# The opening stage of an adaLN block with linear attention and a mixture of experts, put into another order

## The chip, the cores and the metric

The kernel runs on one core of one Trainium2 chip. The metric is the device time of one execution in microseconds (us), as the median of several runs. A profile of one further execution gives the time of each instruction on each engine: TensorE (PE, with weight loads as PEld), VectorE (DVE), ScalarE (ACT), GpSimd (POOL) and the queue of SyncE (SP), which issues most DMAs.

## What is computed

The input `x` has 2 batches of 1024 tokens with 512 features (float32). A conditioning vector `c` (2 x 512) and a matrix `wmod` (512 x 3072) give six modulation rows per batch.

```python
mod = (_silu(L0_c) @ L0_wmod).reshape(L0_c.shape[0], 6, 1, -1)
sa, ca, ga, sb, cb, gb = (mod[:, 0], mod[:, 1], mod[:, 2], mod[:, 3], mod[:, 4], mod[:, 5])
ga = (2 * (ga >= 0) - 1) * jnp.maximum(jnp.abs(ga), 0.25)
gb = (2 * (gb >= 0) - 1) * jnp.maximum(jnp.abs(gb), 0.25)
h = _layernorm(x, axis=-1) * (1 + ca) + sa
x = x + ga * _L0_attn_ref(h, ..., L0_attn_Wq, L0_attn_Wk, L0_attn_Wv, L0_attn_Wo)
h = _layernorm(x, axis=-1) * (1 + cb) + sb
x = x + gb * _L0_ffn_ref(h, ...)
```

The attention is linear, with 16 heads of 32: `q` and `k` pass through `elu(x) + 1`, the products `kv` are summed over all tokens of a batch, and the rows are divided by `q` times the sum of `k`. The second half is a mixture of 32 experts, of which each token uses four, and one shared expert. So `sa` and `ca` are needed before the first projection; `ga`, `sb`, `cb` and `gb` only when the attention of a whole batch is summed up.

## The kernel before

Each engine has its own instruction stream, written out by hand; semaphores order the streams. Tokens are handled in 16 tiles of 128 (`NT`), four tiles to a group (`GT`, `NG` = 4 groups), features in four chunks of 128 (`C`).

The stages are: the **opening** (loads, modulation rows, norms of group 0, weights of the attention split into a high and a low part); the **attention loop** over groups `g` and tiles `j`, with products k, v and q per tile (lines 807 to 833); the attention output with the second norm and the router; the shared expert; the experts; and the sum of their rows.

**Loads.** SP issues all loads in the order of lines 296 to 312: `c`, the modulation parts SA and CA (1 MB each), group 0 of `x` (1 MB), GA, SB, the weight `wk`, CB, GB, `wv`, `wq`, groups 1 and 2 of `x`, `wo`, group 3 of `x`, and two small ones. The six parts lie in `w_big`, where the high parts of the attention's weights are written later, so ACT's `split_att` (543) waits for the product that read a part.

**Modulation.** `modulation` (782) multiplies `silu(c)`, two stationary columns, with 512 columns of one part, in four steps over the features, through the numbered products of `product` (752), which share two PSUM banks with everything else that is numbered. PE does SA and CA, transposes their rows into columns (792), does GA and SB, transposes `x` of group 0 (`x_transposes`, 777), then CB and GB. DVE takes each product out with `mod_row` (1062): one copy, or five linked steps for the two gates.

**Spreading.** The four late parts are needed as rows on all 128 partitions (`modrow`). `spread` (801) multiplies a two-row selector by a modulation row, once for each of the first eight tiles, after that tile's q product; `mod_spread` on DVE (1118) copies the result.

**Norms and h.** `norms` (1044) on DVE takes statistics of four tiles, lets ACT take the square root (`std`, 525) and writes `xn`. PE transposes `xn` by chunks. ACT's `h_high` (532) applies the modulation columns and writes the high part; DVE's `h_low` (1124) computes the same value again and writes the remainder. `split_att` (ACT 543, DVE 1134) does the same for the weights: the k product waits for WK's split, v for WV's, q for WQ's. The k and v products use h as stationary operand, q the weight. Each float32 product of the loop is three matmuls (748 to 750).

**Order on DVE.** `modcol` (1087), norms of group 0, GA and SB rows, four `h_low`, the CB row, split WK, the GB row, split WV, split WQ, then the loop: `feature` (1093) takes the exponential that ACT made (`exps`, 554) and writes k or q. At `g == 0, j == 0` DVE does the norms of group 1, from which PE transposes at j = 1.

```python
            for m in range(C):
                h_low(0, m)
            mod_row(CB)
            split_att(WK)
            mod_row(GB)
            split_att(WV)
            split_att(WQ)
```

Of the kernel before, what the change touches and what calls it, by code (L numbers as in the profile page):

```python
# [12 lines left out]
F32 = mybir.dt.float32  # L13
# [36 lines left out]
ROWS = (GA, SB, CB, GB)  # L50


def layer(nc, x, wq, wk, wv, wo, router, bias, gate, up, down, sgate, sup, sdown, c, wmod, out):
    with ExitStack() as ctx:
        place = {}

        def sb(name, shape, dt=F32):
            place[name] = nc.sbuf_base
            return ctx.enter_context(nc.sbuf_tensor(name, shape, dt))
# [5 lines left out]
        def sem(name):  # L65
            return ctx.enter_context(nc.semaphore(name))
# [3 lines left out]
        y_dram = nc.dram_tensor("expert_rows", [TOK * K, D], F32).ap()  # L70

# [16 lines left out]
        c_silu = sb("c_silu", [P, C, B])  # L88
# [59 lines left out]
        modr = {part_: row for part_, row in zip((SA, CA, GA, SB, CB, GB), (  # L148
            scratch[0:B, 4 * D:5 * D], scratch[0:B, 5 * D:6 * D], work[0:B, 6 * D:7 * D], work[0:B, 7 * D:8 * D],
            scratch[0:B, 4 * D:5 * D], scratch[0:B, 5 * D:6 * D]))}  # L150
        of_batch = top[0:B, 0:B * P].rearrange("p (b n) -> p b n", b=B)
# [3 lines left out]
        wm = w_big[:, :].rearrange("p (a c n) -> p a c n", a=6, c=C)  # L155
# [45 lines left out]
        silu_c, modr_ready, mod_col_done, mod_col_ready = (sem(n) for n in ("silu_c", "modr_ready", "mod_col_done", "mod_col_ready"))  # L201
# [35 lines left out]
        for part_ in range(6):  # L237
            number["mod", part_] = len(number)
        for g in range(NG):
            for j in range(GT):  # L240
                number["k", g, j] = len(number)
                number["q", g, j] = len(number)
                if GT * g + j < B * len(ROWS):
                    number["spread", GT * g + j] = len(number)
# [37 lines left out]
        def _(sp):  # L282
# [10 lines left out]
            def load_mod(part_):  # L293
                sp.dma_start(wm[:, part_, :, :], wm_v[:, part_, :, :]).then_inc(wmod_loaded[part_], 16)
# [12 lines left out]
            load_x(1)  # L307
            load_x(2)
            load_att(WO, wo)
            load_x(3)  # L310
# [68 lines left out]
        def _(pool):  # L379
# [11 lines left out]
            pool.memset(vbuf[:, :, :, P:], 1.0).then_inc(consts, 1)  # L391
            link(pool.memset(ident[:, :], 0.0))
# [36 lines left out]

            for i in range(2, NT + 2):  # L430
# [90 lines left out]
        def _(sc):  # L521
            sc.wait_ge(c_loaded, 16)
            sc.activation(c_silu[:, :, :], c_t[:, :, :], ACT.Silu).then_inc(silu_c, 1)
# [19 lines left out]
            def split_att(n):  # L543

                if n == WK:
                    sc.wait_ge(mod_col_ready, 1)
                elif n == WO:
                    sc.wait_ge(prod_done, number["q", NG - 1, GT - 1] + 1)
                else:
                    sc.wait_ge(prod_done, number["mod", (SA, GA, SB)[n]] + 1)  # L550
                sc.wait_ge(att_loaded[n], 16)
                sc.activation(att_hi[n][:, :, :], w_att[:, n, :, :], ACT.Copy).then_inc(att_split, 1)
# [14 lines left out]
            for n in (WK, WV, WQ):  # L567
                split_att(n)
# [168 lines left out]
        def _(pe):  # L737
            pe.wait_ge(consts, 11)
# [13 lines left out]
            def product(key, steps, width=P):  # L752
                n = number[key]
                if n >= 2:
                    pe.wait_ge(prod_read, n - 1)
                for s, operands in enumerate(steps):
                    out, first, last = ps[0:width, 2 + n % 2, :], s == 0, s == len(steps) - 1
# [24 lines left out]
            def modulation(part_):  # L782
                pe.wait_ge(wmod_loaded[part_], 16)
                product(("mod", part_), [(c_silu[:, kc, :], wm[:, part_, kc, :]) for kc in range(C)], width=B)

            pe.wait_ge(silu_c, 1)
            modulation(SA)
            modulation(CA)

            pe.wait_ge(modr_ready, CA + 1)  # L790
            for m in range(2 * C):
                mm = pe.transpose(ps[:, 4, B * m:B * (m + 1)], modr[m // C][:, m % C * P:(m % C + 1) * P], ident[0:B, 0:B])
            mm.then_inc(mod_col_done, 1)
            modulation(GA)
            modulation(SB)
            for m in range(C):
                x_transposes(0, m)
            modulation(CB)
            modulation(GB)

            def spread(n):

                r, b = divmod(n, B)
                pe.wait_ge(modr_ready, ROWS[r] + 1)
                product(("spread", n), [(of_batch[:, b, :], modr[ROWS[r]])])

            for g in range(NG):
                hi, lo = hT_hi[g % 2], hT_lo[g % 2]
                pe.wait_ge(tr_read, tnum["x", g, C - 1] + 1)
                for j in range(GT):  # L810
# [3 lines left out]
                    product(("k", g, j), [(hi[:, kc, cols], lo[:, kc, cols], wk_hi[:, kc, :], att_lo[:, WK, kc, :]) for kc in range(C)])  # L814
# [13 lines left out]
                    if ("spread", n) in number:  # L828
                        spread(n)
# [204 lines left out]
        def _(ve):  # L1034
# [23 lines left out]
            ve.wait_ge(consts, 11)  # L1058
            def bank(n):
                return ps[:, 2 + n % 2, :]  # L1060

            def mod_row(part_):

                n = number["mod", part_]
                dst, src = modr[part_], bank(n)[0:B, :]
                ve.wait_ge(prod_done, n + 1)
                if part_ in (GA, GB):

                    g2, size = tr[0:B, 0, :], tr[0:B, 1, :]
                    link(ve.tensor_copy(dst, src))  # L1070
                    link(ve.tensor_scalar(g2, dst, 0.0, 2.0, ALU.is_ge, ALU.mult),
                         ve.scalar_tensor_tensor(out=size, in0=dst, scalar=-1.0, in1=dst, op0=ALU.mult, op1=ALU.max))
                    link(ve.tensor_scalar(size, size, 0.25, None, ALU.max))
                    link(ve.scalar_tensor_tensor(out=dst, in0=g2, scalar=-1.0, in1=size, op0=ALU.add, op1=ALU.mult))
                else:
                    link(ve.tensor_scalar(dst, src, 1.0 if part_ in (CA, CB) else 0.0, None, ALU.add))
                ve.sem_inc(prod_read, 1)
                ve.sem_inc(modr_ready, 1)
# [3 lines left out]
            for b in range(B):  # L1082
                ve.tensor_copy(of_batch[:, b, :], ident[0:B, b:b + 1].to_broadcast([B, P]))
            mod_row(SA)
            mod_row(CA)
            ve.wait_ge(mod_col_done, 1)
            ve.tensor_copy(modcol[:, :, :], ps[:, 4, 0:2 * C * B].rearrange("p (m b) -> p m b", b=B)).then_inc(mod_col_ready, 1)
            ve.wait_ge(x_loaded[0], 16)
            norms(0, range(0, GT))
            mod_row(GA)  # L1090
            mod_row(SB)
# [17 lines left out]
            def batch_kv(b):  # L1109

                ve.wait_ge(kv_step, (b + 1) * (T // P))
                for h in range(C):
# [5 lines left out]
            def mod_spread(t):  # L1118
                r, b = divmod(t, B)
                n = number["spread", t]  # L1120
                ve.wait_ge(prod_done, n + 1)
                ve.tensor_copy(modrow[:, b, r, :], bank(n)).then_inc(prod_read, 1)
# [23 lines left out]
            for m in range(C):  # L1146
                h_low(0, m)
            mod_row(CB)
            split_att(WK)
            mod_row(GB)  # L1150
            split_att(WV)
            split_att(WQ)
            for g in range(NG):
                for j in range(GT):
# [11 lines left out]
                    if ("spread", GT * g + j) in number:  # L1166
                        mod_spread(GT * g + j)
# [62 lines left out]

            for i in range(NT + 2):
# [304 lines left out]
```

## Time and profile before

| what | us |
|---|---|
| median of 3 runs | 970.8 |
| lowest and highest run | 967.77 and 973.15 |
| span of the profiled execution, first to last instruction | 969.0 |
| PE busy in it | 790.5 |
| DVE busy | 625.0 |
| ACT busy | 359.2 |
| POOL busy | 403.1 |

For the profiled execution the span is the time that is listed; it lies between the lowest and the highest run and 1.8 us under the median. Busy time is an average over stages with different limits; the opening and the attention loop, to 206 us, are the stages that the change touches.

### The profile page before, as it was taken

The page shows a single profiled execution, that of the slowest core. Times are in us where ns is not written, and L with a number is a line of the kernel's source. Part 1 is how long each engine was busy: PE and PEld are TensorE (multiplying, and loading weights), DVE is VectorE, ACT ScalarE, POOL GpSimd, SP SyncE. Part 2 cuts the span into 40 slices and gives each one's busy share as a digit, 9 for nine tenths or more (in the row PEclk, how much of TensorE's full clock was granted, in tenths as well). Part 3 has the DMA queues.
Part 4 walks back from the last instruction along what each step waited for, and adds up shares of the span by engine and source line. Part 5 has one row for each costly group of instructions (what it writes and reads, how often), then busy time and mean ns, then how long its engine had stood idle before and what let it go on. Part 6 is the DMA issues. An engine that isn't in the chain of part 4 may idle for free.

```text
span 969.0 us, 15373 instructions
## 1 busy us (share of the span) xinstructions
PE 790.5 (82%) x3612; PEld 587.4 (61%) x3614; DVE 625.0 (65%) x1058; ACT 359.2 (37%) x559; POOL 403.1 (42%) x449
## 2 busy tenths in 40 slices
PE   6699999989895789788899978999999899992000
PEld 1377788878662334364777766877887777881000
DVE  3855454247776636878676667676867577653996
ACT  1433223122243341102455656555656455541000
POOL 1000000003756135410466665666666566662565
PEclk9899999999998799898999998999999999997555
DMA  9600000040114100000256565655746566424883
GB/s 341 270 0 1 1 1 1 1 195 1 44 45 165 52 0 1 0 14 20 77 206 219 206 242 199 210 209 202 261 171 235 196 238 216 171 84 191 283 282 126
DMA packets 40172, 130.23 MB, mean 134 GB/s; under 512 B 6281, under 2 KB 6409, under 8 KB 37584
## 3 DMA queue, kind: packets, MB, share of 16 engines
q1 hardware_dynamic: 27264, 91.85, 25.8%
q0 software_dynamic: 12880, 38.03, 11.9%
q8 instruction: 15, 0.25, 0.1%
q14 instruction: 13, 0.11, 0.0%
HBM read 104.68 MB, written 29.36 MB: 138 GB/s over the span
## 4 chain that ended last, share of the span: by engine, by line
PE 47%; DVE 17%; issue 12%; DMA 10%; POOL 9%; ACT 3%; POOLq 1%; DVEq 1%; ACTq 0%; SPq 0%
PE ps L748 10%; PE ps L750 10%; PE ps L749 10%; PE ps L761 8%; DMA work<-h_rows,stage 7%; DVE w_qh L1495 5%; PE ps L892 2%; DVE work L1353 2%; PE ps L927 2%; POOL stage L483 2%; POOL expert_rows L485 2%; POOL stage L457 2%; POOL work L459 1%; PE ps L773 1%; PE ps L743 1%
## 5 line engine op out<-in xcount | busy, mean ns | idle before, releaser
L748 PE MATMUL ps<-hi_ring,xgT_hi 128*128 x320 | 134.1, 419 | 9.8 <-DVE w_big L1405 7.0
L459 POOL DMA_INDIRECT work<-h_rows,stage x81 | 103.9, 1283 | 64.5 <-POOL stage L457 47.9
L750 PE MATMUL ps<-hi_ring,xgT_lo 128*128 x320 | 127.1, 397 | 0.0
L749 PE MATMUL ps<-w_big,xgT_hi 128*128 x320 | 126.5, 395 | 0.0
L1405 DVE TENSOR_TENSOR w_big<-w_big,hi_ring (+1 forms) x64 | 112.4, 1762 | 5.1 <-issue 5.1
L485 POOL DMA_INDIRECT expert_rows<-work,stage x80 | 82.6, 1032 | 75.7 <-POOL stage L483 66.6
L413 POOL TENSOR_TENSOR xs<-xs,scratch 128x512 f32<-128x512 f32 x12 | 15.7, 1315 | 234.8 <-DVEq L1265 234.8
L667 ACT ACTIVATE hi_ring<-w_big (+1 forms) x64 | 94.7, 1484 | 15.2 <-issue 9.4
L748 PEld LDWEIGHTS ps<-hi_ring,xgT_hi 128*128 128x128 f32 x320 | 61.2, 191 | 20.8 <-issue 10.9
L1398 DVE TENSOR_TENSOR xgT_lo<-ps,xgT_hi 128x512 fp32r<-128x512 f32 x81 | 56.0, 691 | 24.8 <-ACT xgT_hi L663 20.0
L750 PEld LDWEIGHTS ps<-hi_ring,xgT_lo 128*128 128x128 f32 x320 | 61.1, 191 | 13.5
L749 PEld LDWEIGHTS ps<-w_big,xgT_hi 128*128 128x128 f32 x320 | 61.3, 192 | 10.2 <-issue 0.2
L748 PE MATMUL ps<-hi_ring,actT_hi 128*128 x160 | 63.3, 396 | 2.2 <-DVE actT_lo L1450 2.1
L1442 DVE TENSOR_SCALAR work<-ps 128x512 f32<-128x512 f32 x80 | 55.3, 691 | 14.9 <-PE ps L750 6.4
L709 ACT ACTIVATE work<-work 128x256 f32<-128x256 f32 x80 | 32.9, 411 | 85.1 <-DVE work L1442 85.1
L1446 DVE TENSOR_TENSOR work<-work 128x256 f32<-128x256 f32 x80 | 34.0, 425 | 46.5 <-ACT work L709 46.5
L1495 DVE SCALAR_TENSOR_TENSOR w_qh<-w_qh,pk 128x512 f32<-128x512 f32 x48 | 59.5, 1239 | 7.0 <-DVE w_qh L1492 0.2
L927 PE MATMUL ps<-ident,work 128*128 128x128 f32 x324 | 50.5, 279 | 15.9 <-DMA work<-h_rows,stage 15.7
L1099 DVE TENSOR_SCALAR scratch<-scratch 128x512 f32<-128x512 f32 x32 | 13.6, 426 | 76.6 <-ACT scratch L560 76.6
L750 PE MATMUL ps<-hi_ring,actT_lo 128*128 x160 | 62.6, 391 | 0.0
L749 PE MATMUL ps<-w_big,actT_hi 128*128 x160 | 62.5, 391 | 0.0
L1450 DVE TENSOR_TENSOR actT_lo<-ps,actT_hi 128x256 fp32r<-128x256 f32 x80 | 33.7, 421 | 43.5 <-ACT actT_hi L699 43.3
(224 smaller groups left out, 1713.4 us busy)
## 6 DMA issues: line engine op xcount, KB each, us to landing
w_big<-in_gate_dram SPq DMA_DIRECT2D x32, 512.0 KB, 3.5
w_big<-in_up_dram SPq DMA_DIRECT2D x32, 512.0 KB, 4.6
w_big<-in_down_dram SPq DMA_DIRECT2D x32, 512.0 KB, 6.0
w_qh<-expert_rows SPq DMA_DIRECT2D x16, 1024.0 KB, 5.0
w_big<-in_wmod_dram SPq DMA_DIRECT2D x6, 1024.0 KB, 12.8
xs<-in_x_dram SPq DMA_DIRECT2D x4, 1024.0 KB, 15.1
h_rows<-work SPq DMA_DIRECT2D x4, 1024.0 KB, 4.3
out_dram<-xs SPq DMA_DIRECT2D x16, 256.0 KB, 2.2
```

The source lines that it names most:

```text
L459: pool.indirect_dma_start(out=xg[:, par, :], out_offset=None, in_=h2_dram, in_offset=bass.IndirectOffsetOnAxis(ap=stage[:, par, 0:1], axis ...
L485: pool.indirect_dma_start(out=y_dram, out_offset=bass.IndirectOffsetOnAxis(ap=stage[:, par, 1:2], axis=0), in_=ye[:, par, :], in_offset=No ...
L667: sc.activation(hi_ring[:, bass.ds(base + at, n)], w_big[:, bass.ds(base + at, n)], ACT.Copy)\
L748: pe.matmul(out, hi, w_hi, start=first, stop=False)
L749: pe.matmul(out, hi, w_lo, start=False, stop=False)
L750: return pe.matmul(out, lo, w_hi, start=False, stop=last)
L761: mm = pe.matmul(out, *operands, start=first, stop=last)
L927: mm = pe.transpose(ps[:, par, m * P:(m + 1) * P], xg[:, par, m * P:(m + 1) * P], ident[:, :])
L1398: ve.tensor_tensor(xgT_lo[:, par, :], ps[:, par, :], xgT_hi[:, par, :].bitcast(F32), ALU.subtract).then_inc(xgT_ready, 1)
L1405: ve.tensor_tensor(w.bitcast(F32R), w, hi_ring[:, bass.ds(base + at, n)].bitcast(F32), ALU.subtract).then_inc(w_ready, 1)
L1442: ve.tensor_scalar(guc[:, par, :], ps[:, 2 + par, :], -ALPHA, ALPHA, ALU.max, ALU.min).then_inc(guc_ready, 1)
L1495: ins = ve.scalar_tensor_tensor(out=rows[:, 0, :], in0=rows[:, k, :], scalar=weight(k), in1=rows[:, 0, :], op0=ALU.mult, op1=ALU.add)
```

## The change

- **Loads.** `x` of group 0 comes first, then SA, CA, WK, WV, WQ, group 1 of `x`, then the four late parts, WO, group 2 of `x` and the small loads. Group 3 of `x` is loaded after the late products are done, since CB now lies in its place. SA and CA lie elsewhere in `w_big`, the other late parts in the later columns of `qh`, so that the attention's weights wait for no modulation product.
- **Products.** `silu(c)` is padded with zeros to 32 columns. Each part's product writes its own 32 partitions of one PSUM bank, that is, its own column group of the array; the parts alternate inside each step over the features. SA and CA are done first, the four late parts in one block after the q product of the fourth tile.
- **Columns.** DVE copies both rows at once, PE transposes them in four instructions, DVE makes `modcol` with two. PE transposes two chunks of `x` ahead of that.
- **Norms first.** DVE does the norms of group 0 before the modulation columns. ACT calls Sqrt and Exp once on a small tile ahead of their first use. ACT splits WK before the `h_high` of group 0.
- **Chunk by chunk.** The first k product waits for each chunk of h by itself. DVE splits WK after the first `h_low`.
- **Rows.** `mod_rows` on DVE finishes all four late rows in five steps after the fourth tile's features; SP stores them to DRAM and loads them back, broadcast to 128 partitions, one DMA for each batch. The eight spreads on PE, their copies on DVE and their numbers in `product` are gone. DVE waits for the store before it writes `kvx`, and DVE and POOL wait for the loads before the attention output.

```diff
-ROWS = (GA, SB, CB, GB)
+ROWS = (GA, GB, SB, CB)
+Q = 32
...
+        mod_in = scratch[0:2 * Q, 4 * D:5 * D]
+        mod_rest = scratch[:, 5 * D:6 * D]
+        c_silu = top[:, 0:C * Q].rearrange("p (c q) -> p c q", c=C)
...
-        wm = w_big[:, :].rearrange("p (a c n) -> p a c n", a=6, c=C)
+        wm = {SA: w_big[:, CB * PART:(CB + 1) * PART].rearrange("p (c n) -> p c n", c=C),
+              CA: w_big[:, GB * PART:(GB + 1) * PART].rearrange("p (c n) -> p c n", c=C),
+              GA: qh[:, :, GC:2 * GC], GB: qh[:, :, 2 * GC:3 * GC], SB: qh[:, :, 3 * GC:4 * GC],
+              CB: xs[:, NT - GT:NT, :]}
...
             sp.dma_start(c_t[:, :, :], c).then_inc(c_loaded, 16)
+            load_x(0)
             load_mod(SA)
             load_mod(CA)
-            load_x(0)
-            load_mod(GA)
-            load_mod(SB)
             load_att(WK, wk)
-            load_mod(CB)
-            load_mod(GB)
             load_att(WV, wv)
             load_att(WQ, wq)
             load_x(1)
+            for part_ in ROWS:
+                load_mod(part_)
+            load_att(WO, wo)
             load_x(2)
...
+            sp.wait_ge(mod_rest_done, 1)
+            load_x(3)
+            sp.wait_ge(mod_rest_ready, 1)
+            sp.dma_start(mod_dram.rearrange("r b d -> (r b) d"), mod_rest).then_inc(mod_stored, 16)
+            sp.wait_ge(mod_stored, 16)
+            for b in range(B):
+                sp.dma_start(modrow[:, b, :, :], mod_dram[:, b, :].partition_broadcast(P)).then_inc(modrow_loaded, 16)
...
-            sc.wait_ge(consts, 11)
+            sc.wait_ge(consts, 12)
+            sc.activation(first_use[:, 0:1], eps_col[:, :], ACT.Sqrt)
             std(0)
+            sc.activation(first_use[:, 1:2], eps_col[:, :], ACT.Exp)
+            split_att(WK)
             sc.wait_ge(mod_col_ready, 1)
...
+            def modulation(parts_, done):
+                for part_ in parts_:
+                    pe.wait_ge(wmod_loaded[part_], 16)
+                for kc in range(C):
+                    for q, part_ in enumerate(parts_):
+                        mm = pe.matmul(ps[q * Q:(q + 1) * Q, 5, :], c_silu[:, kc, :], wm[part_][:, kc, :],
+                                       start=(kc == 0), stop=(kc == C - 1))
+                mm.then_inc(done, 1)
...
             pe.wait_ge(silu_c, 1)
+            modulation((SA, CA), mod_in_done)
+            for m in range(2):
+                x_transposes(0, m)
+            pe.wait_ge(mod_in_ready, 1)
+            for m in range(C):
+                mm = pe.transpose(ps[:, 4, 2 * Q * m:2 * Q * (m + 1)], mod_in[:, m * P:(m + 1) * P], ident[0:2 * Q, 0:2 * Q])
             mm.then_inc(mod_col_done, 1)
+            for m in range(2, C):
                 x_transposes(0, m)
...
-                    if ("spread", n) in number:
-                        spread(n)
+                    if n == GT - 1:
+                        modulation(ROWS, mod_rest_done)
...
+            def mod_rows():
...
+                ve.wait_ge(mod_rest_done, 1)
+                link(ve.tensor_copy(mod_rest, ps[:, 5, :]))
+                link(ve.tensor_scalar(g2, gates, 0.0, 2.0, ALU.is_ge, ALU.mult),
+                     ve.scalar_tensor_tensor(out=size, in0=gates, scalar=-1.0, in1=gates, op0=ALU.mult, op1=ALU.max))
+                link(ve.tensor_scalar(size, size, 0.25, None, ALU.max),
+                     ve.tensor_scalar(plus, plus, 1.0, None, ALU.add))
+                link(ve.scalar_tensor_tensor(out=gates, in0=g2, scalar=-1.0, in1=size, op0=ALU.add, op1=ALU.mult))
+                ve.sem_inc(mod_rest_ready, 1)
...
-            for m in range(C):
+            h_low(0, 0)
+            split_att(WK)
+            for m in range(1, C):
                 h_low(0, m)
-            mod_row(CB)
-            split_att(WK)
-            mod_row(GB)
             split_att(WV)
             split_att(WQ)
```

## Rows read from the trace of the kernel before

**Rows 1.** The page's head.

```profile
span 969.0 us, 15373 instructions
```

**Rows 2.** Windows view: length, busy time by engine (PE, PEld, DVE, ACT, POOL), clock, DMA.

```profile
45.42:60.32 14.90, 13.98 (x51) 10.41 (x52) 10.77 (x21) 4.66 (x6) 0.00 (x0) 0.89 0.01 1
60.32:206.00 145.68, 145.68 (x702) 117.35 (x701) 63.67 (x122) 40.49 (x63) 0.00 (x0) 1.00 0.00 1
```

**Rows 3.** Waits of PE up to 51 us: total, times, longest.

```profile
PE ps L748 <- DVE att_lo L1137: 2.6, 1, 2.6
```

**Rows 4.** Chain that ended last, to 120 us: start, us, what.

```profile
1.22 5.37 DMA w_big<-in_wmod_dram
6.72 8.65 PE ps L761 x16
...
64.11 1.05 PE ps L761 x2
```

**Rows 5.** Timeline of SP's queue: start, us, what.

```profile
2.24 0.51 SPq L288 DMA_DIRECT2D xs<-in_x_dram  x1
```

**Rows 6.** DMA view, that issue alone: size, us to landing.

```profile
xs<-in_x_dram SPq DMA_DIRECT2D x1, 1024.0 KB, 9.8
```

**Rows 7.** Timeline of DVE: start, us, what, idle before it.

```profile
11.96 0.68 DVE L1076 TENSOR_SCALAR scratch<-ps 2x512 f32<-2x512 f32 x1 [7.72 <-PE ps L761]
...
17.07 2.46 DVE L1046 BATCH_NORM_STATS2 stats<-xs 128x6 f32<-128x512 f32 x4
...
21.86 1.91 DVE L1055 TENSOR_SCALAR work<-xs,meanvar,rstd 128x512 f32<-128x512 f32 x4
...
27.83 0.81 DVE L1129 TENSOR_SCALAR scratch<-ps,modcol 128x512 f32<-128x512 f32 x1 [0.32 <-DVE work L1076]
28.67 0.69 DVE L1131 TENSOR_TENSOR hT_lo<-scratch,hT_hi 128x512 fp32r<-128x512 f32 x1
...
43.08 2.29 DVE L1137 TENSOR_TENSOR att_lo<-w_qh,wv_hi 128x2048 fp32r<-128x2048 f32 x1 [0.25 <-DVE scratch L1074]
...
56.35 1.92 DVE L1055 TENSOR_SCALAR work<-xs,meanvar,rstd 128x512 f32<-128x512 f32 x4
```

**Rows 8.** Timeline of ACT.

```profile
20.02 1.28 ACT L530 ACT_TABLE_LOAD   x1 [17.39 <-DVE meanvar L1050]
...
32.02 0.78 ACT L540 ACTIVATE hT_hi<-ps,modcol 128x512 fp32r<-128x512 f32 x1 [0.68 <-PE ps L743]
...
34.50 1.90 ACT L552 ACTIVATE wv_hi<-w_qh 128x2048 fp32r<-128x2048 f32 x1
...
51.20 0.60 ACT L560 ACTIVATE scratch<-ps 128x512 f32<-128x512 f32 x1 [2.12 <-PE ps L750]
```

**Rows 9.** Line 761, modulation products: ns minimum, median, maximum, first and last start.

```profile
L761 PEld LDWEIGHTS ps<-w_big,c_silu x48: 80/85/127, 6.7 to 38.9; 128*2 128x2 f32 x48
L761 PE MATMUL ps<-w_big,c_silu x48: 591/592/1057, 6.7 to 39.3; 128*2 128x512 f32 x48
```

**Rows 10.** Timeline of PE.

```profile
16.28 0.65 PE L792 MATMUL ps<-ident,scratch 2*128 2x2 f32 x8 [0.93 <-DVEq L1078]
...
23.83 1.09 PE L743 MATMUL ps<-ident,work 128*128 128x128 f32 x8
...
30.87 1.12 PE L743 MATMUL ps<-ident,work 128*128 128x128 f32 x4 [0.34 <-DVE hT_lo L1131]
...
45.42 0.50 PE L748 MATMUL ps<-wv_hi,hT_hi 128*128 128x512 f32 x1 [2.58 <-DVE att_lo L1137]
...
48.28 0.39 PE L748 MATMUL ps<-hT_hi,wq_hi 128*128 128x512 f32 x1
...
51.09 1.12 PE L761 MATMUL ps<-work,top 2*128 2x512 f32 x2
...
60.32 0.60 PE L743 MATMUL ps<-ident,work 128*128 128x128 f32 x4
```

**Rows 11.** Windows view of PE alone: length, busy time, granted clock (1.00: 2.4 GHz), DMA.

```profile
56.00:58.00 2.00, 2.00 (x6) 0.55 0.00 0
```

More of the change, by code:

```diff
@@ L70, in layer @@
         y_dram = nc.dram_tensor("expert_rows", [TOK * K, D], F32).ap()
+        mod_dram = nc.dram_tensor("mod_rows", [4, Q, D], F32).ap()
         xs = sb("xs", [P, NT, D])
@@ L87, in layer @@
         c_t = sb("c_t", [P, C, B])
-        c_silu = sb("c_silu", [P, C, B])
+        first_use = sb("first_use", [P, 2])
         modcol = sb("modcol", [P, 2 * C, B])
@@ L200, in layer @@
         att_split, att_ready, hT_split, attnT_split = (sem(n) for n in ("att_split", "att_ready", "hT_split", "attnT_split"))
-        silu_c, modr_ready, mod_col_done, mod_col_ready = (sem(n) for n in ("silu_c", "modr_ready", "mod_col_done", "mod_col_ready"))
+        silu_c, mod_in_done, mod_in_ready = (sem(n) for n in ("silu_c", "mod_in_done", "mod_in_ready"))
+        mod_col_done, mod_col_ready = sem("mod_col_done"), sem("mod_col_ready")
+        mod_rest_done, mod_rest_ready, mod_stored, modrow_loaded = (
+            sem(n) for n in ("mod_rest_done", "mod_rest_ready", "mod_stored", "modrow_loaded"))
         dve_step = sem("dve_step")
@@ L236, in layer @@
         number = {}
-        for part_ in range(6):
-            number["mod", part_] = len(number)
         for g in range(NG):
@@ L391, in _ @@
             pool.memset(vbuf[:, :, :, P:], 1.0).then_inc(consts, 1)
+            pool.memset(c_silu[:, :, B:Q], 0.0).then_inc(consts, 1)
             link(pool.memset(ident[:, :], 0.0))
@@ L522, in _ @@
             sc.wait_ge(c_loaded, 16)
-            sc.activation(c_silu[:, :, :], c_t[:, :, :], ACT.Silu).then_inc(silu_c, 1)
+            sc.activation(c_silu[:, :, 0:B], c_t[:, :, :], ACT.Silu).then_inc(silu_c, 1)
             def std(n):
@@ L543, in split_att @@
             def split_att(n):
-                if n == WK:
-                    sc.wait_ge(mod_col_ready, 1)
-                elif n == WO:
+                if n == WO:
                     sc.wait_ge(prod_done, number["q", NG - 1, GT - 1] + 1)
-                else:
-                    sc.wait_ge(prod_done, number["mod", (SA, GA, SB)[n]] + 1)
                 sc.wait_ge(att_loaded[n], 16)
@@ L566, in _ @@
                 h_high(0, m)
-            for n in (WK, WV, WQ):
+            for n in (WV, WQ):
                 split_att(n)
@@ L750, in split_product, with product @@
                 return pe.matmul(out, lo, w_hi, start=False, stop=last)
-            def product(key, steps, width=P):
+            def product(key, steps, width=P, chunk_ready=None):
                 n = number[key]
@@ L756, in product @@
                 for s, operands in enumerate(steps):
+                    if chunk_ready is not None:
+                        pe.wait_ge(tr_read, chunk_ready + s + 1)
                     out, first, last = ps[0:width, 2 + n % 2, :], s == 0, s == len(steps) - 1
@@ L780, in x_transposes @@
                 transposes(tnum["x", g, m], [xn[:, j, m * P:(m + 1) * P] for j in range(GT)])
-            def modulation(part_):
-                pe.wait_ge(wmod_loaded[part_], 16)
-                product(("mod", part_), [(c_silu[:, kc, :], wm[:, part_, kc, :]) for kc in range(C)], width=B)
-            pe.wait_ge(silu_c, 1)
[L787 to L792, printed above, removed]
+            def modulation(parts_, done):
[6 more added lines that the diff above has]
+                mm.then_inc(done, 1)
+            pe.wait_ge(silu_c, 1)
+            modulation((SA, CA), mod_in_done)
[4 more added lines that the diff above has]
+                mm = pe.transpose(ps[:, 4, 2 * Q * m:2 * Q * (m + 1)], mod_in[:, m * P:(m + 1) * P], ident[0:2 * Q, 0:2 * Q])
             mm.then_inc(mod_col_done, 1)
-            modulation(GA)
-            modulation(SB)
-            for m in range(C):
+            for m in range(2, C):
                 x_transposes(0, m)
[L798 to L805, printed above, removed]
             for g in range(NG):
                 hi, lo = hT_hi[g % 2], hT_lo[g % 2]
-                pe.wait_ge(tr_read, tnum["x", g, C - 1] + 1)
+                if g:
+                    pe.wait_ge(tr_read, tnum["x", g, C - 1] + 1)
                 for j in range(GT):
@@ L813, in _ @@
                     pe.wait_ge(att_ready, WK + 1)
-                    product(("k", g, j), [(hi[:, kc, cols], lo[:, kc, cols], wk_hi[:, kc, :], att_lo[:, WK, kc, :]) for kc in range(C)])
+                    product(("k", g, j), [(hi[:, kc, cols], lo[:, kc, cols], wk_hi[:, kc, :], att_lo[:, WK, kc, :]) for kc in range(C)],
+                            chunk_ready=tnum["x", 0, 0] if n == 0 else None)
                     if n:
@@ L1056, in norms, with mod_columns @@
                                      ALU.subtract, ALU.mult).then_inc(xn_ready, 1)
-            ve.wait_ge(consts, 11)
+            ve.wait_ge(consts, 12)
             def bank(n):
                 return ps[:, 2 + n % 2, :]
[L1062 to L1078, printed above, removed]
+            def mod_columns():
+                ve.wait_ge(mod_in_done, 1)
+                ve.tensor_copy(mod_in, ps[0:2 * Q, 5, :]).then_inc(mod_in_ready, 1)
+                ve.wait_ge(mod_col_done, 1)
+                both = ps[:, 4, 0:2 * Q * C].rearrange("p (m a q) -> p a m q", m=C, a=2)
+                ve.tensor_copy(modcol[:, 0:C, :], both[:, 0, :, 0:B])
+                ve.tensor_scalar(modcol[:, C:2 * C, :], both[:, 1, :, 0:B], 1.0, None, ALU.add).then_inc(mod_col_ready, 1)
@@ new lines, in mod_rows @@
+            def mod_rows():
+                gates, plus = mod_rest[0:2 * Q, :], mod_rest[3 * Q:4 * Q, :]
+                g2, size = tr[0:2 * Q, 0, :], tr[0:2 * Q, 1, :]
+                ve.wait_ge(mod_rest_done, 1)
[6 more added lines that the diff above has]
+                ve.sem_inc(mod_rest_ready, 1)
@@ L1116, in batch_kv @@
                 ins.then_inc(kv_read, 1)
[L1118 to L1122, printed above, removed]
             def h_low(g, m):
@@ L1165, in _ @@
                         h_low(g + 1, 3)
-                    if ("spread", GT * g + j) in number:
-                        mod_spread(GT * g + j)
+                    if GT * g + j == GT - 1:
+                        mod_rows()
                     if g + 2 < NG and j == 3:
```

25 lines of the change are left out of this document (6 added, 19 removed).

## The prediction

> **What bounds the kernel now.** I read the page's head first: the span [rows 1] is the sum's base. Then the windows view, cut at two matmuls: the first v product of the attention loop (45.42) and the first transposes for token group 1 (60.32). From 60.32 to 206.00, where the loop ends, PE is busy for 145.68 of 145.68 us; between the two cuts for 13.98 of 14.90 [rows 2]. So in the loop a microsecond taken off PE's work, or off the time at which its stream starts, is a microsecond of the span; what follows hangs on the loop's end and only shifts. Before 45.42 it is different: PE idles, and the waits view names `att_lo` from DVE as the last thing it waited for [rows 3]. The chain shows that stretch as loads, then modulation products, then a DVE row of small steps [rows 4]. The opening is therefore read as a dependency chain, and the loop as PE work.
>
> **What the opening costs after the change.** Loads: `x` group 0 is now the first megabyte. Before, the first one took from 1.22 to 6.6 [rows 4], and the third landed at 2.24 + 9.8 = 12.0 [rows 5, 6]. That is 2.7 us apiece, with the order changed and the sizes not: x0 at 6.6, SA 9.3, CA 12.0, WK 14.7, WV 17.4, WQ 20.1, x1 22.8, the four late parts by 33.5. SP issues the same fourteen loads. Only the last, x3, is queued behind a wait.
>
> Norms of group 0: bn_stats to the last xn write took 17.07 to 23.77, 6.7 us [rows 7], of it 1.28 a table load on ACT [rows 8], which now runs ahead of the wait. So 6.6 + 5.4 = 12.0, hidden behind CA's landing.
>
> SA and CA products: they start at 12.0, where PE has idled as it had at 6.72. Sixteen passes (eight f32 products of two passes each) took 8.65 us there [rows 4]. The second eight took from DVE's copy of the first row at 11.96 to 15.37, 0.43 us each [rows 4, 7]; sixteen at that rate are 6.9, so 1.8 is the slow start.
>
> What no row shows is two column groups of the array at work together. The bounds: **below**, all groups at once, so that a pass costs 0.43 divided by the groups. **Above**, each pass runs to its end before the next group's begins: 0.59 for one alone and 0.085 for its weight load [rows 9], 0.68. I take neither. Each product comes as two passes on one group, and passes on one group follow at 0.43; in issue order only the second pass of a product can run beside the first pass of the next group's. So n products cost (n + 1) x 0.43: 3.9 for eight, plus 1.8, is 5.7. Products end at 17.7.
>
> A rule speaks on this. The Trainium skill, page "TensorE: Matmul & The Clock Gate", section "Part 3: Packing small matmuls", reports a speedup of 2.38 for three column groups with 512 moving columns. By it the late sixteen products would take 13.8 / 2.38 = 5.8 us at most instead of my 7.3, an estimate from that page's figure; no run here shows it yet.
>
> Then PE transposes two chunks of x (1.1) while DVE copies the products (0.68, as before) [rows 7, 10]. The four transposes of the modulation rows and the copies to `modcol` took 16.28 to 17.07 before [rows 7, 10]. I put 1.0, with two copies for one. `modcol` is ready at 17.7 + 2.1 = **19.8**.
>
> From there DVE and ACT set the pace. ACT's first h_high: 0.8 [rows 8]. On DVE one h_low is 27.83 to 29.36, 1.53; a weight split 2.3 [rows 7]. In the new order: 0.8 + h_low 0 (1.53) + split WK (2.3) + h_low 1 (1.53) is 6.2. Then PE's transposes of chunk 3, which wait for h_low 1, at the slow clock 1.12 [rows 10]; h_high 0.8; h_low 3 to 9.6. ACT splits WV (1.9) from 8.1, DVE's part follows from 10.0: v can start 12.3 after `modcol`, at **32.1** against 45.42. The new chunk waits of the first k product are hidden here, as PE waits for WV longer still. WK's ACT half is hidden behind the modulation.
>
> From v to the second cut: v takes 48.28 - 45.42 = 2.9, q 2.8 (to 51.1) [rows 10]. PE has been mostly idle from 19 to 32, so I charge v with another slow start. Its price: before, this stretch of 14.9 held v and q (5.7), k and v (5.6), a spread (1.05) and 0.92 idle [rows 2]; the other 1.6 is the half clock, 0.55 at 56 to 58 [rows 11]. So q ends at 32.1 + 5.7 + 1.6 = 39.4. The norms of group 1 finished at 58.27, 7.1 after q's exponential began at 51.20 [rows 7, 8]; with 0.1 before it, xn is ready at 46.6. PE has only k and v of the next tile until then (5.6) and waits 1.6, a wait that takes the place of the spread and of the short wait there before. The cut moves from 60.32 to 46.6: **-13.7**.
>
> **In the loop.** Seven more spreads go, of 1.05 each [rows 4]: -7.35. Their DVE copies go too, and hide. The four late products come in at the end of group 0: sixteen products, 17 x 0.43 = **+7.3**, all on PE's busy stretch. DVE's `mod_rows` behind them is five steps of no more than 0.69, 3.4. It holds up the norms of group 2 (5.4, with ACT's square root queued behind) and the next k feature (1.15): ready 9.9 after the products' end. PE needs that feature for the second k product of group 1, after two kv (1.1 each) and k, v, q (8.4): 10.6. Hidden by 0.7; each microsecond beyond it would count. The store and the two broadcast loads through DRAM are hidden by more than 100 us of loop before `modrow` is read, and by the wait for q's products which SP has next; POOL has nothing to do until then. The late x3 has most of four tiles (8.4 + 1.1 each) to land. `c_silu`'s memset on POOL ends long before 12.0.
>
> **Sum:** -13.7 - 7.35 + 7.3 = -13.7; 969.0 becomes 955.3. The profile lists the span, and the runs' median of 970.8 is 1.8 above it, so I forecast **957**.
>
> **Rivals.** With p the cost of a pass in the groups, the gain is about 24.9 - 48 p (sixteen passes at the start, 32 late); it is nothing at p = 0.52.
> 1. *No overlap: the groups change nothing* (p = 0.43). The start is 2.9 later (8.65 for 5.7), the late products cost 13.8. Gain 10.8 + 7.35 - 13.8 = 4.3: **966.5**. For it: every pass in this trace follows its predecessor at 0.43 or more. Against: none of them was in another column group.
> 2. *All groups at once.* SA and CA take 8 x 0.43 + 1.8 = 5.3, the late four 8 x 0.43 + 0.1 = 3.6: gain 14.1 + 7.35 - 3.6 = 17.9, **952.9**. For it: the groups write different partitions. Against: two passes per product in one queue. The Trainium skill's packing section quoted above describes such starts side by side.
> 3. *Draining between groups* (p = 0.68), the case of the other sign. The start costs 16 x 0.68 + 1.8 = 12.7, 7.0 more than I take; the late products 21.8. Gain 6.7 + 7.35 - 21.8 = -7.7: **978.5**. It decides from p = 0.52. For it: a pass by itself lasts 0.59, so waiting for its end is enough. Against: passes with unlike weights overlap their ends here. The Trainium skill, page "TensorEngine Tiling (Array Packing)", section "Key Properties", says that a change of the tiling mode drains the engine, a change of tile alone not; if it bears on each group, this is the time.
>
> **How the numbers follow.** Forecast 0.45, rival 1 0.27, rival 2 0.20, rival 3 0.08. Each case moves by 1.6 if a slow start of PE falls out or comes twice. The range goes from rival 2 with one fewer (951) to rival 1 with one more (968); that leaves out rival 3 and little else. A difference of 0.5%, 4.9 us, is about what a measurement can tell from none. Forecast and rival 2 are faster by more; rival 1's 4.3 is just inside, and I give 0.08 of its 0.27 to faster. So faster 0.73, same 0.19, slower 0.08.
>
> **What would show it.** Start of the first v product at 32 (step by step: SA and CA from 12.0, `modcol` at 19.8); transposes of group 1 at 46.6 after an idle of 1.6; the late products one block of about 7.3 after the fourth q; no spread; PE without idle from there to the loop's end at 192.3. A block of 14 speaks for rival 1, 3.6 for rival 2, 22 for rival 3. I am wrong on another ground if CA lands later than 12, if the half clock lasts through the loop's first tiles, or if PE waits for DVE after `mod_rows`.

## The result, and the profile after

The changed kernel takes 949.3 us (median of four runs) against 971.2 before: the ratio is 0.9768, 95% interval 0.9743 to 0.9792, a gain of 21.9 us. The forecast was 957, the range 951 to 968: the direction was right, the size was not. The profiled execution took 945.81 with a span of 944.0, so what lies around the span is 1.8 us, as the forecast took it.

Windows view of the changed kernel, cut at the same two matmuls and at 185.38, which is as far behind the loop's last kv block (the products `kv` of a tile) as 206.00 is in [rows 2]; columns as there:

```profile
0.00:31.53 31.53, 12.62 (x49) 6.86 (x50) 16.56 (x30) 13.77 (x16) 2.77 (x20) 0.89 0.95 357
31.53:44.42 12.89, 11.17 (x48) 8.93 (x48) 9.19 (x19) 4.96 (x7) 0.00 (x0) 1.00 0.51 193
44.42:185.38 140.96, 140.90 (x719) 116.29 (x720) 63.68 (x123) 39.92 (x63) 0.00 (x0) 1.00 0.08 25
```

The first v product starts at 31.53 instead of 45.42, the transposes of group 1 at 44.42 instead of 60.32. Note the clock of 1.00 in the second line, where [rows 2] have 0.89: the half clock that the forecast charged there is absent. In the loop PE is busy for 140.90 of 140.96.

Timeline of PE in the changed kernel, which answers to [rows 10]; the opening, the two cuts, the late block and the last kv block of the loop:

```profile
12.26 5.30 PE L797 MATMUL ps<-w_big,top 128*32 128x512 f32 x16 [12.26 <-DMA w_big<-in_wmod_dram]
17.50 1.09 PE L751 MATMUL ps<-ident,work 128*128 128x128 f32 x8
18.52 0.46 PE L807 MATMUL ps<-ident,scratch 64*128 64x64 f32 x4
...
25.42 1.11 PE L751 MATMUL ps<-ident,work 128*128 128x128 f32 x4 [2.99 <-DVE hT_lo L1130]
26.19 0.77 PE L756 MATMUL ps<-wk_hi,hT_hi 128*128 128x512 f32 x1
...
31.53 0.50 PE L756 MATMUL ps<-wv_hi,hT_hi 128*128 128x512 f32 x1 [0.86 <-DVE att_lo L1136]
...
44.42 0.66 PE L751 MATMUL ps<-ident,work 128*128 128x128 f32 x4 [1.72 <-DVE work L1062]
...
67.34 0.63 PE L797 MATMUL ps<-w_qh,top 128*32 128x512 f32 x3
67.36 0.62 PE L797 MATMUL ps<-xs,top 128*32 128x512 f32 x1
67.79 0.60 PE L797 MATMUL ps<-w_qh,top 128*32 128x512 f32 x3
...
70.91 1.16 PE L783 MATMUL ps<-vbuf,work 128*128 128x129 f32 x8
...
184.19 1.95 PE L783 MATMUL ps<-vbuf,work 128*128 128x129 f32 x16
```

The 32 passes of the four late products go four at a time: a round starts at 67.34 with its four passes inside 0.02 us, the next at 67.79, and the block is over after 3.57. That is rival 2, not the forecast. In the loop's last tile the kernel before reached the same kv block at 204.81, so the loop ends 20.6 earlier:

```profile
204.81 1.95 PE L773 MATMUL ps<-vbuf,work 128*128 128x129 f32 x16
```

The sixteen passes of SA and CA, merged into the first line of the timeline above, show the same in the opening: they start in eight rounds of two, 0.01 to 0.04 apart inside a round. The rounds follow each other at 0.82 to 0.86 until 15.64 and at 0.43 to 0.45 from then on. The profile lists the clock of the slow rounds as 1.00, so this slow start isn't shown to be the half clock.

DVE, which answers to [rows 7]: the second `modcol` write, the WK and WV splits.

```profile
19.10 0.15 DVE L1076 TENSOR_SCALAR modcol<-ps 128x8 f32<-128x8 f32 x1
...
21.63 2.28 DVE L1136 TENSOR_TENSOR att_lo<-w_qh,wk_hi 128x2048 fp32r<-128x2048 f32 x1
...
29.18 2.29 DVE L1136 TENSOR_TENSOR att_lo<-w_qh,wv_hi 128x2048 fp32r<-128x2048 f32 x1 [0.26 <-ACT wv_hi L557]
```

And the clock, windows view of PE alone, which answers to [rows 11]:

```profile
24.00:26.00 2.00, 0.58 (x3) 0.50 1.06 388
26.00:28.00 2.00, 2.00 (x7) 0.50 1.04 384
28.00:30.00 2.00, 2.00 (x7) 0.67 1.05 387
30.00:32.00 2.00, 1.14 (x5) 1.00 1.06 390
```

PE is at 1.2 GHz for most of the first k product, which runs from 26.19, and back at 2.4 GHz before v begins. The clock fell between 22 and 24 (0.62 there), after PE had been busy for 0.23 of the two microseconds before.

**What a time can tell here.** Behind the loop the code is the same in all kernels below. In their profiles that stretch lasts from 759.8 to 769.0 (764.2 in the kernel before). So a difference of 2 or 3 between two medians says little, and the verdicts are read from where things stand in the trace up to the loop's end.

### The profile page after: what moved, and what is told of

Its sections match the earlier page's. It is cut to its first block and busy times, and to the rows that moved or that the text cites. A ratio compares the mean times of both kernels' runs of the same rounds, so it can differ in the third digit from the quotient of the medians.

```text
span 944.0 us, 15302 instructions
## 1 busy us (share of the span) xinstructions
PE 767.5 (81%) x3592; PEld 585.0 (62%) x3594; DVE 616.6 (65%) x1042; ACT 359.2 (38%) x561; POOL 396.7 (42%) x450
## 5 line engine op out<-in xcount | busy, mean ns | idle before, releaser
L468 POOL DMA_INDIRECT work<-h_rows,stage x81 | 97.1, 1199 | 64.5 <-POOL stage L466 55.0
L756 PEld LDWEIGHTS ps<-hi_ring,xgT_hi 128*128 128x128 f32 x320 | 61.2, 191 | 22.4 <-issue 12.3
L492 POOL COPY stage<-top 128x1 int32 (+1 forms) x80 | 51.2, 640 | 20.7 <-ACT work L713 20.3
## 6 DMA issues: line engine op xcount, KB each, us to landing
w_qh<-in_wmod_dram SPq DMA_DIRECT2D x3, 1024.0 KB, 19.9
```

What stands on the lines that cost most here:

```text
L468: pool.indirect_dma_start(out=xg[:, par, :], out_offset=None, in_=h2_dram, in_offset=bass.IndirectOffsetOnAxis(ap=stage[:, par, 0:1], axis ...
L492: pool.tensor_copy(stage[:, par, 1:2], tab[:, bass.ds(u, 1), 1]).then_inc(staged, 1)
L756: pe.matmul(out, hi, w_hi, start=first, stop=False)
```

## The experiments

Every kernel is the changed one with an edit, of which the main lines are shown. The ratio is to the kernel before, timed beside it, whose median was 968.8 to 971.2. "Cut" is the start of the transposes of group 1, "last kv" that of the loop's last kv block. The start varies by itself: SA and CA's sixteen passes took from 5.13 to 6.55 where the loads were in the new order. The steps are therefore compared by their lengths.

| kernel | median us | ratio to the kernel before (95%) | v starts | cut | last kv |
|---|---|---|---|---|---|
| before | 971.2 | | 45.42 | 60.32 | 204.81 |
| changed | 949.3 | 0.9768 (0.9743 to 0.9792) | 31.53 | 44.42 | 184.19 |
| changed again | 948.4 | 0.9769 (0.9724 to 0.9814) | 31.63 | 44.53 | 184.26 |
| late products part by part | 954.5 | 0.9831 (0.9787 to 0.9874) | 33.37 | 46.27 | 191.21 |
| WK split last | 952.8 | 0.9794 (0.9746 to 0.9842) | 35.30 | 48.10 | 187.88 |
| spread on PE | 959.6 | 0.9873 (0.983 to 0.9916) | 32.55 | 45.46 | 194.82 |
| norms early | 949.3 | 0.9787 (0.9743 to 0.983) | 32.26 | 43.32 | 183.04 |
| WK on POOL | 945.6 | 0.976 (0.9714 to 0.9806) | 29.69 | 42.59 | 182.35 |
| WK and WV on POOL, norms early | 950.1 | 0.979 (0.9753 to 0.9827) | 32.41 | 43.30 | 183.04 |
| loads as before | 952.5 | 0.9825 (0.9789 to 0.986) | 33.93 | 46.88 | 186.61 |
| changed, third time | 949.5 | 0.9774 (0.9728 to 0.982) | 32.71 | 45.63 | 185.38 |
| WK on POOL, norms early | 945.5 | 0.9721 (0.9674 to 0.9769) | 29.85 | 40.88 | 180.62 |
| late products, two steps each | 953.5 (one run) | | 32.69 | 45.58 | 185.41 |

**The changed kernel again.** No edit.

> The changed kernel once more, timed and profiled beside the runs below. Theory (the gain is made in the opening and the loop): the loop's last kv block starts at 184.2 again, 20.6 earlier than before, and the stretch behind it takes what it took in the kernel before, 764 within 2 or 3, whichever way one run falls. Rival (part of the gain is made in the experts): that stretch is again 760 or less, 4 below the kernel before, and the time is about 946.

The last kv block stands at 184.26, as the theory has it. The stretch behind it lasted 760.9 in this profile, between what the theory (761 to 767) and the rival (760 or less) expected. By the medians (948.4 to 949.5, less 1.8, less the place of that block) the changed kernel has 762 to 763 there; the kernel before, by its medians beside these runs (968.8 to 971.2), has 762 to 764.6. So 20.6 of the gain stand at the loop's end, and the rival has at most about 2; whether these are anything but the spread of that stretch stays open.

**Late products part by part.**

```diff
-                for kc in range(C):
-                    for q, part_ in enumerate(parts_):
+                steps = [(kc, q) for kc in range(C) for q in range(len(parts_))]
+                if len(parts_) > 2:
+                    steps.sort(key=lambda step: step[1])
+                for kc, q in steps:
```

> The four late products are issued part by part, all four steps of one column group before the next group's. Theory (a pass that waits for its own group holds up whatever stands behind it, and the groups ran together only because neighbours in the issue order were in different groups): the block grows from 3.6 to between 12.5 and 13.8 and the time by 9 to 10. Rival (each group works through its own products, in whatever order they were issued): the block stays at 3.6 and the time does not move.

PE's timeline of this kernel, the block and the kv behind it:

```profile
69.18 5.83 PE L799 MATMUL ps<-w_qh,top 128*32 128x512 f32 x21
74.42 0.62 PE L799 MATMUL ps<-xs,top 128*32 128x512 f32 x1
...
77.97 1.16 PE L783 MATMUL ps<-vbuf,work 128*128 128x129 f32 x8
```

The block takes 8.8, which is neither. The starts of the passes say why: the first group's eight begin at 69.18, 69.63, 70.06, 70.49, 70.92, and so on; the second group's first begins at 70.93, with the first group's fifth. The third starts at 72.67, the fourth at 74.42, each 1.75 after the one before, four passes of 0.43. The tile names show it at the last border: the first pass of the fourth group (`xs`) starts at 74.42, ahead of three passes of the group before it (`w_qh`) at 74.84, 75.27 and 75.70. The reading is that a group takes in four passes, one that runs and three that wait, and only then does the issue order stop. It takes the passes to be issued in the order of the program, which no view here shows.

**Late products, two steps of each part in turn.**

```diff
+                    steps.sort(key=lambda step: (step[0] // 2, step[1]))
```

> The four late products, two steps (four passes) of one column group, then two of the next, and so on. Theory (a group takes one running and three waiting passes out of the issue order, so four in a row hold up nobody): the block stays at 3.6 to 4.2. Rival (what part by part showed is a rule by the length of a product, not by places in a queue): about half of the growth seen there, 6 or more.

```profile
68.50 0.64 PE L799 MATMUL ps<-w_qh,top 128*32 128x512 f32 x3
68.54 0.62 PE L799 MATMUL ps<-xs,top 128*32 128x512 f32 x1
...
72.11 1.16 PE L783 MATMUL ps<-vbuf,work 128*128 128x129 f32 x8
```

The edit is that of the run before with another sort. Four passes go in a row to one group, and all four groups start within 0.04; the block takes 3.61, as the reading of the part-by-part run has it, in the one run made. From the cut to the last kv block it is 139.83 against 139.77 in the changed kernel.

**WK split last on DVE.**

```diff
-            h_low(0, 0)
-            split_att(WK)
-            for m in range(1, C):
+            for m in range(C):
                 h_low(0, m)
+            split_att(WK)
             split_att(WV)
```

> DVE splits the weight of k after all four low parts of h instead of after the first. Theory (DVE's chain from the modulation columns sets the start of v, and PE's slow start was paid by the first k product while v's weight was not ready): DVE's work ahead of v is the same, but k now starts about 3 later, still at the slow clock, and ends after v's weight is ready; v starts 1.5 to 2.5 later than 31.5 and the time is 1 to 2.5 longer. Rival (only DVE's chain counts): v starts within 0.5 of 31.5 and the time does not move.

```profile
30.21 0.79 PE L756 MATMUL ps<-wk_hi,hT_hi 128*128 128x512 f32 x1 [4.64 <-DVE att_lo L1136]
...
35.30 0.40 PE L756 MATMUL ps<-wv_hi,hT_hi 128*128 128x512 f32 x1
```

k takes 5.09 for its twelve matmuls, 0.43 each nearly to the end, where twelve at the full clock take 2.7, and nothing hides it: DVE had v's weight ready at 32.4. From `modcol` (20.64 here, 19.25 in the changed kernel) to v it is 14.7 instead of 12.3: 2.4 more, at the upper end of what the theory gave. The absolute 3.8 holds 1.4 of a later `modcol`, which this edit does not touch.

**Spread on PE again.** Eight products with a one-hot selector, two in each of tiles 4 to 7, and their copies on DVE; no store, no broadcast loads.

```diff
-            sp.dma_start(mod_dram.rearrange("r b d -> (r b) d"), mod_rest).then_inc(mod_stored, 16)
...
+                pe.matmul(ps[:, 5, :], of_batch[b][rows, :], mod_rest[rows, :], start=True, stop=True).then_inc(spread_done, 1)
```

> The late rows are spread by eight products on PE again, two in each of the tiles 4 to 7, with copies on DVE, in place of the store and the broadcast loads. Theory (a spread costs PE's stream 1.24, the difference of two tiles with and without one in the kernel before, not the 1.05 taken in the prediction): the loop ends 9.9 later, up to 12 if a copy is late, and the time grows as much. Rival (1.05 each): 8.4. A third, that the DRAM way has a price of its own which comes back here: less than 7.

From the cut to the last kv block: 149.36 (45.46 to 194.82) against 139.77. That is 9.6 for eight, 1.20 each. That is near the theory's 9.9, above the 8.4 of 1.05 each, and the way through DRAM costs the path nothing that shows.

**Norms of group 1 early.**

```diff
                     feature("k", g, j)
+                    if g == 0 and j == 0:
+                        ve.wait_ge(x_loaded[1], 16)
+                        variance(1, range(GT, 2 * GT))
...
                     feature("q", g, j)
```

> DVE takes the statistics of group 1 ahead of the q feature of the first tile, while it waits for that q. Theory (PE's idle 1.7 at 42.7 is the norms of group 1 being late behind that feature): the idle is gone, everything after is 1.7 earlier, time 1.7 shorter, about 947.5. Rival (the square root on ACT, which stands behind q's exponential, is what is late): the idle shrinks by less than 0.7.

```profile
43.32 0.60 PE L751 MATMUL ps<-ident,work 128*128 128x128 f32 x4
```

The transposes follow without the idle of 1.72: from v to the cut 11.06 instead of 12.89. The theory's mechanism holds by the trace; the median, 949.3, does not show so little.

**The low part of k's weight on POOL.**

```diff
+            for n in (WK,):
+                pool.wait_ge(att_split, n + 1)
+                pool.tensor_tensor(att_lo[:, n, :, :], w_att[:, n, :, :], att_hi[n][:, :, :].bitcast(F32), ALU.subtract)\
+                    .then_inc(att_pool, 1)
...
-            h_low(0, 0)
-            split_att(WK)
-            for m in range(1, C):
+            for m in range(C):
                 h_low(0, m)
             split_att(WV)
```

> The low part of the weight of k is made by POOL, which is idle there, not by DVE between two low parts of h. Theory (DVE's chain from the modulation columns sets the start of v): 2.3 go from it, POOL takes about 5 from 16.5 to 21.8, ahead of need; v starts at 29.4 instead of 31.5 and the time is about 2 shorter. Rival (PE's slow clock takes over): the first k product, at the slow clock, ends only at 29 to 30 and v starts less than 1.2 earlier. Another: POOL's pass over the weight slows DVE's writes beside it, and nothing is won.

From `modcol` (19.46) to v it is 10.2 instead of 12.3, so the chain is 2.0 shorter. POOL took 4.5 and was done by 21.5. The first low part of h, which started 0.3 before that, was held up a little (0.69 in the changed kernel):

```profile
21.23 0.84 DVE L1136 TENSOR_TENSOR hT_lo<-scratch,hT_hi 128x512 fp32r<-128x512 f32 x1
```

**The low parts of both weights on POOL, norms early.** As the two before, with WV on POOL too and ACT's split of WV ahead of its wait for the modulation columns.

```diff
+            for n in (WK, WV):
+                pool.wait_ge(att_split, n + 1)
...
             split_att(WK)
+            split_att(WV)
             sc.wait_ge(mod_col_ready, 1)
```

> POOL makes the low parts of the weights of k and v, ACT splits v's weight before it waits for the modulation columns, and the statistics of group 1 are taken early. Theory (DVE's chain, then PE's first k product): v starts at 28 to 29, the idle of 1.7 is gone, the time is 4 to 5 shorter than the changed kernel, 944 to 945. Rival (POOL takes 5 to 6 for each and v's comes late, after 27.5): v starts no earlier than with k's weight alone on POOL.

Timeline of DVE, then of POOL, in that kernel:

```profile
21.79 4.57 DVE L1140 TENSOR_TENSOR hT_lo<-scratch,hT_hi 128x512 fp32r<-128x512 f32 x1
...
27.12 0.69 DVE L1140 TENSOR_TENSOR hT_lo<-scratch,hT_hi 128x512 fp32r<-128x512 f32 x1
```

```profile
21.31 4.51 POOL L421 TENSOR_TENSOR att_lo<-w_qh,wv_hi 128x2048 fp32r<-128x2048 f32 x1
```

The theory falls, by a mechanism that neither side named. The same DVE operation takes 0.69 with POOL idle and 4.57 when it starts 0.5 after POOL's; it ends 0.5 after POOL does. The first low part of h is late by 3.9 and k starts at 28.64: what left DVE's chain came back as a stall in it.

**Loads in the order of before**, everything else changed.

```diff
-            load_x(0)
             load_mod(SA)
             load_mod(CA)
+            load_x(0)
+            load_mod(GA)
+            load_mod(SB)
             load_att(WK, wk)
+            load_mod(CB)
+            load_mod(GB)
             load_att(WV, wv)
```

> Only the order of the loads is put back: SA, CA, x of group 0, then the late parts between the weights. Theory (the loads' order matters by what lands last for the next step): x lands at 12.0 instead of 6.7 and the weight of k at 20.0 instead of 14.6, ACT splits it until 21.9 ahead of the first high part of h, so the chain from there starts 2.5 to 3 later; v's start and the time move by 2.5 to 3. Rival (the order of loads is most of the earlier start): 8 or more. Third (all hidden): less than 0.7.

x lands at 12.0 and the modulation columns are ready at 19.2, as early as in the changed kernel. But ACT, whose split of WK stands ahead of the first high part of h, gets WK only at 19.9:

```profile
19.89 1.91 ACT L559 ACTIVATE wk_hi<-w_qh 128x2048 fp32r<-128x2048 f32 x1 [3.17 <-DMA w_qh<-in_wk_dram]
21.70 1.43 ACT L551 ACTIVATE hT_hi<-ps,modcol 128x512 fp32r<-128x512 f32 x2
```

The high parts start at 21.70 instead of 19.29, and v, the cut and the last kv block all stand 2.4 later. The loads' new order is worth 2.4 of the 20.6. Most of the earlier start is work that no longer stands between `modcol` and v: that stretch is 12.3 in the changed kernel against 28.3 (17.15 to 45.42) in the kernel before. How it divides between the norms put first, the late rows taken out and the order on DVE, no run takes apart.

**The two edits that held, together**, with ACT's split of WV ahead of its wait.

```diff
+            for n in (WK,):
+                pool.wait_ge(att_split, n + 1)
...
+                        variance(1, range(GT, 2 * GT))
...
             split_att(WK)
+            split_att(WV)
             sc.wait_ge(mod_col_ready, 1)
```

> The two edits that held, together: POOL makes the low part of k's weight only, DVE takes the statistics of group 1 ahead of the first q feature, and ACT splits v's weight before it waits for the modulation columns. Theory (two separate waits on the path): from the modulation columns to v 10.0 instead of 12.3, from v to the transposes of group 1 11.1 instead of 12.9; the loop ends about 4 earlier, the time is 944.5 to 946. Rival (the two edits overlap: with v earlier, the norms of group 1 are no longer early enough, or POOL's pass holds up DVE as it did with both weights): less than 2.5 in all.

```profile
29.85 0.50 PE L762 MATMUL ps<-wv_hi,hT_hi 128*128 128x512 f32 x1 [0.43 <-DVE att_lo L1146]
...
40.88 0.60 PE L757 MATMUL ps<-ident,work 128*128 128x128 f32 x4
...
180.62 1.95 PE L789 MATMUL ps<-vbuf,work 128*128 128x129 f32 x16
```

From `modcol` (20.45) to v it is 9.4 instead of 12.3, 0.8 less than with WK on POOL alone; ACT's earlier split of WV came in with it and was not tested by itself. Here POOL was done by 21.27, before the first low part of h began at 22.22, which took 0.69. From v to the cut it is 11.03, and the loop ends at 180.62 against 185.38 of the changed kernel timed beside it, where SA and CA took 6.33 (6.38 here): 4.8 earlier. The medians are 945.5 and 949.5. Against the kernel before, the ratio is 0.9721; its interval overlaps that of the changed kernel (0.9774, 0.9728 to 0.982), so the 4 us rest on the trace. By the place of the last kv block it is the best version of those run; by its median WK on POOL alone (945.6) is as fast.

> The changed kernel in five rounds, beside the next one: 948 to 950, last kv block at 184 to 185.

The third profile of the changed kernel has its last kv block at 185.38, 1.2 later than the first: SA and CA took 6.33 instead of 5.30, and everything behind moved with them.

## Why the prediction was right and wrong

**The chain of the opening held, one term of it in part by luck.** CA's products began at 12.26 (forecast 12.0), took 5.30 (5.7), `modcol` was ready at 19.25 (19.8), v started at 31.53 (32.1). DVE's order from `modcol` on was the bound: taking 2.3 of work out of it (WK on POOL) moved v by 2.0, while the old order of loads, which delays x by 5.2 but the first high part of h by 2.4, moved it by 2.4. The luck is in the 5.7. The two groups started side by side, so the block's own cost is that of eight rounds, 8 x 0.43 = 3.4, where (n + 1) x 0.43 = 3.9 was forecast, and 5.30 is rival 2's term. In eleven profiles the block took 5.13 to 6.55, since the slow pace held for about four of its rounds in some and for nearly all eight in others; that is 1.7 to 3.1 on top of the 3.4, and the forecast's 1.8 is the low end.

**Step that failed: the late products at 7.3.** "Only the second pass of a product can run beside the first pass of the next group's" took the issue order to stop at a pass whose group is busy. It doesn't: by the two runs on the order of issue a group takes in four passes first. So the block cost 3.57, as rival 2 had it (3.6), and 3.7 of the miss is this term. Draining between groups, rival 3's 22, is out too. The Trainium skill, page "TensorE: Matmul & The Clock Gate", section "Part 3: Packing small matmuls", was nearer: 13.8 / 3.57 is a speedup of 3.9 for four groups, against the 2.38 that it reports for three.

**Step that failed: a second slow start charged to v.** The half clock came, but it was paid by the first k product, which ran from 26.19 while v's weight wasn't ready before 31.4. WK split last shows the price when nothing hides it: 2.4. The rows of the kernel before did not put this price on v either: PE's clock there is 1.00 from 46 to 54, while v, q and the spread run, and 0.59 and 0.55 only from 54 to 58, during the next k. What set off that second fall, no run here shows. With v at the full clock the cut came 15.9 earlier instead of 13.7, 2.2 of the miss (1.6 for the clock, 0.6 for the earlier v).

**Step that failed: a spread at 1.05.** That was the time between its first matmul and the next instruction's. PE's stream lost more: with a spread, tiles of the kernel before are 10.34 to 10.39 apart, without 9.10. One tile with and one without, cut at their kv blocks, in the windows view:

```profile
76.36:86.71 10.35, 10.35 (x47) 7.87 (x47) 3.86 (x7) 2.12 (x4) 0.00 (x0) 1.00 0.01 2
168.38:177.48 9.10, 9.10 (x45) 7.65 (x44) 2.24 (x4) 1.80 (x3) 0.00 (x0) 1.00 0.01 2
```

Seven spreads at 1.24 are 8.7, not 7.35; on PE again they cost 1.20 each. This is 1.3 of the miss.

**Step that failed: the cover after `mod_rows`, 0.7 to spare.** PE did wait for DVE there. First DVE's k feature, then the k product on PE that needs it:

```profile
80.37 0.69 DVE L1110 SCALAR_TENSOR_TENSOR work<-ps,scratch 128x512 f32<-128x512 f32 x1
81.21 0.47 PE L756 MATMUL ps<-wk_hi,hT_hi 128*128 128x512 f32 x1
```

The feature was ready at 81.06, 10.15 after the late products' end (9.9 worked out). PE was there sooner than the 10.6 worked out: a kv block was put at its busy time of 1.1, but the next k follows after 0.81 to 0.91, which makes 10.0. So instead of 0.7 to spare, 0.3 is lost: the tile from kv at 80.10 to kv at 90.42 takes 10.32 where such a tile takes 10.03. The store, the broadcast loads and x3 cost nothing that shows, as forecast; the wait of 1.6 before the transposes of group 1 is there, 1.72.

The terms close: 15.9 + 8.7 - 3.6 - 0.3 = 20.7, and the loop's last kv block is 20.6 earlier. The forecast had 13.7 there. The medians differ by 21.9; the other 1.3 lies behind the loop, within what that stretch varies by.

**The range** ended at 951: rival 2 with one slow start fewer, but with the spread still at 1.05. At 1.24 it would have reached 950, and 0.7 would still have been missing.

## What to carry to other kernels

Price an instruction on a busy stream by the difference of two periods with and without it, not by its own duration. Charge a slow start of the clock only to work that nothing hides: an early product that has to wait for its partner anyway pays it for free. Before work is moved to an idle engine, ask which of its neighbours shares that engine's way to memory.

## What the runs showed of the hardware that was not expected

Column groups: float32 products of 32 stationary columns in four groups ran at 0.11 per pass, four at a time, with starts 0.007 apart in a round; as far as two runs show, a group takes up to four passes out of the issue order before it holds up the others (8.8 for eight in a row, 3.61 for four). Where those passes wait is not shown.

POOL and DVE: with a 128x2048 subtraction on POOL (4.51), a 128x512 subtraction on DVE, both of whose inputs lie in SBUF, took 4.57 instead of 0.69. When POOL's pass ended 0.3 after the start, it took 0.84; both times it ended 0.5 after POOL did. DVE's operation just ahead of it, which reads PSUM, ran beside POOL's pass over the other weight and kept its 0.81. The Trainium skill, page "SBUF — State Buffer", section "SBUF: two separate sides", describes an exclusive lock between the two engines, held for a whole instruction, when DVE has two SBUF inputs while POOL reads SBUF; this trace agrees, 4.57 for 0.69.
